# First attention scores in single PSUM banks with one maximum each, instead of in pairs of banks

## The edit

First scores go one unit at a time. Each unit is one matmul into one bank of a ring of four and one reduce over 448 scores, so an image has 175 reduces instead of 88. A unit may be written when the unit four before it has been reduced. The units of a turn are spread evenly over it, each sorted by its relative position among the second scores; a turn of 6 second scores has 6 to 7 first, one of 7 has 8 at most, and in a full turn a first score comes at the start and one at the end. The output matmuls and their scaling sit at place 5 of this order. The run-ahead (36 units) and the places of the token normalisation stay the same in units. The matmuls, their shapes and their number do not change.

```diff
@@ -337,37 +337,30 @@
             x = turns[k % NTURN][-1]
             return [(c, int(k < 0)) for c in range(NQ) if last_of[c] == x]
 
-        OUT_PLACE = {6: 3, 7: 3, 4: 2}
-
-
-        NP = -(-FP // 2)
-        AHEAD = 18
-        assert NP % 2 == 0 and AHEAD % 2 == 0 and NK * 4 % 2 == 0
-
-        jobs = [(0, u) for u in range(AHEAD, NP)] + [(1, u) for u in range(AHEAD)]
+        AHEAD = 36
+
+        jobs = [(0, u) for u in range(AHEAD, FP)] + [(1, u) for u in range(AHEAD)]
         NJ = len(jobs)
 
-        def pair_units(u):
-
-            return range(2 * u, min(2 * u + 2, FP))
-
-        def last_pair(c):
-
-            return (min(NK * 4 * (c + 1), FP) - 1) // 2
+        def last_unit(c):
+
+            return min(NK * 4 * (c + 1), FP) - 1
 
         def jobs_until(k):
 
             return -(-NJ * sum(scores_of[:k]) // sum(scores_of))
 
-        PLACES = {(6, 3): (1, 3, 5), (6, 4): (0, 2, 4, 6), (7, 3): (1, 3, 5), (7, 4): (1, 3, 5, 7)}
-
-        def jobs_at(k, place, last):
+        def turn_order(k, last=False):
 
             first, n = jobs_until(k), jobs_until(k + 1) - jobs_until(k)
-            at_ = PLACES[scores_of[k], n] if k < NTURN - 1 else (2,) * n
-            return [(first + i, *jobs[first + i]) for i in range(n) if at_[i] == place and not (last and jobs[first + i][0])]
-
-        MB = 4
+            order = [((i + 0.5) / n, 0, first + i) for i in range(n)]
+            order += [((i + 0.5) / scores_of[k], 1, i) for i in range(scores_of[k])]
+            order = [(("first", "second")[kind], i) for _, kind, i in sorted(order)]
+            order.insert(OUT_AT, ("out", 0))
+            return [(what, i) for what, i in order if not (what == "first" and last and jobs[i][0])]
+
+        OUT_AT = 5
+        MB, RB = 4, 4
 
         def turn(j, total, banks):
 
...
@@ -377,7 +370,7 @@
 
         row_turn = {}
         for c in range(1, NQ + 1):
-            need = jobs.index((0, last_pair(c)) if c < NQ else (1, last_pair(0))) + 1
+            need = jobs.index((0, last_unit(c)) if c < NQ else (1, last_unit(0))) + 1
             row_turn[1 + min(k for k in range(NTURN) if jobs_until(k + 1) >= need)] = c
 
         assert all(turns[k][-1] < (first_of + [NSTEP])[c] for k, c in row_turn.items()) and len(row_turn) == NQ
...
@@ -1253,15 +1245,13 @@
 
             def consume(b, p, u, j, done):
 
-                mine = pair_units(u)
-                t, k, at_ = mine[0] // NK, len(mine), MB + 2 * (j % 2)
+                t = u // NK
                 rows = tile_rows(t)
-                assert tile_rows(mine[-1] // NK) == rows
                 dve.wait_ge(att["score1"], done)
-                dve.tensor_reduce(mxp[0:rows, p, 2 * u:2 * u + k], ps[0:rows, at_:at_ + k, 0:KN], AX_X, ALU.max)\
+                dve.tensor_reduce(mxp[0:rows, p, u:u + 1], ps[0:rows, MB + j % RB, 0:KN], AX_X, ALU.max)\
                    .then_inc(att["ring"], 1)
-                c = mine[-1] // (4 * NK)
-                if u == last_pair(c):
+                c = t // 4
+                if u == last_unit(c):
                     k, rows = len(chunk_tiles(c)), tile_rows(4 * c)
                     dve.wait_ge(att["ring"], done)
                     at_ = 4 * ((NQ * p + c) % 2)
...
@@ -1308,20 +1298,21 @@
 
             def image_steps(b, p, first=False, last=False):
                 for k in range(NTURN):
-                    for place in range(scores_of[k] + 1):
-                        if place == OUT_PLACE[scores_of[k]]:
+                    for what, j in turn_order(k, last):
+                        if what == "out":
                             for c, late in chunk_ended(k - 2):
                                 if not (late and first):
                                     weighted(b - late, (p + late) % 2, c)
-                        for j, ahead, u in jobs_at(k, place, last):
+                        if what == "first":
+                            ahead, u = jobs[j]
                             consume(b + ahead, (p + ahead) % 2, u, j, b * NJ + AHEAD + j + 1)
                             if j == LN_AT:
                                 sum_slot(b)
-                            if j == LN_AT + 1:
+                            if j == LN_AT + 2:
                                 mean_slot(b)
-                            if j == LN_AT + 9:
+                            if j == LN_AT + 18:
                                 square_sum(b)
-                            if j == LN_AT + 10:
+                            if j == LN_AT + 20:
                                 variance_slot(b)
 
             for u in range(AHEAD):
...
@@ -1653,11 +1644,9 @@
                     pe.wait_ge(att["ring"], done)
                 if u == 0:
                     pe.wait_ge(att[f"load{p}"], b * 56 + 112 - 56 * p)
-                for n in pair_units(u):
-                    t, m = n // NK, n % NK
-                    last = pe.matmul(ps[:, MB + 2 * (j % 2) + n % 2, 0:KN], q2[p][0:96, T * t:T * t + T],
-                                     k2[p][0:96, KN * m:KN * m + KN], start=True, stop=True)
-                last.then_inc(att["score1"], 1)
+                t, m = u // NK, u % NK
+                pe.matmul(ps[:, MB + j % RB, 0:KN], q2[p][0:96, T * t:T * t + T], k2[p][0:96, KN * m:KN * m + KN],
+                          start=True, stop=True).then_inc(att["score1"], 1)
 
             def max_row(b, p, c, w, done=0):
 
...
@@ -1722,15 +1711,17 @@
             def image_steps(b, p, first=False, last=False):
                 for k in range(NTURN):
                     mine = [(x, i) for x in turns[k] for i in range(len(units[x]))]
-                    for place in range(scores_of[k] + 1):
-                        if place == OUT_PLACE[scores_of[k]]:
+                    for what, j in turn_order(k, last):
+                        if what == "out":
                             for c, late in chunk_ended(k - 2):
                                 if not (late and first):
                                     out_values(b - late, c)
-                        for j, ahead, u in jobs_at(k, place, last):
-                            produce(b + ahead, (p + ahead) % 2, u, j, b * NJ + AHEAD + j - 1)
-                        if place < scores_of[k]:
-                            second_scores(b, p, *mine[place], last)
+                        if what == "first":
+                            ahead, u = jobs[j]
+                            done = turn(j, AHEAD if first else NJ, RB)[1]
+                            produce(b + ahead, (p + ahead) % 2, u, j, b * NJ + AHEAD + done)
+                        if what == "second":
+                            second_scores(b, p, *mine[j], last)
                     for i, x in enumerate(turns[k - 1]):
                         if k:
                             key_sums(b, p, x, last)
...
@@ -1787,7 +1778,7 @@
             pe.wait_ge(s_clear2, 1)
             pe.wait_ge(prep["xcopy"], NK * G)
             for u in range(AHEAD):
-                produce(0, 0, u, u, u - 1)
+                produce(0, 0, u, u, u - RB + 1)
             max_row(0, 0, 0, 0)
             image_steps(0, 0, first=True)
             for i in range(B // 2 - 1):
```

More of the change, by code:

```diff
@@ L407, in place_of @@
             return w - int(last and w > row_unit[NQ])
-        LN_AT = 27
+        LN_AT = 54
         NX = -(-NT // 4)
@@ L661, in image_steps @@
                             tokens(b - late, (p + late) % 2, c)
-                    for place in range(scores_of[k] + 1):
[L663 to L667, removed]
+                    for what, j in turn_order(k):
+                        if what == "first" and j == LN_AT + 4:
+                            center_slot(b)
+                        if what == "first" and j == LN_AT + 26:
+                            normalize_slot(b, p)
             image_steps(0, 0, first=True)
```

## The computation

```python
def _L1_attn_ref(x, Wq, bq, Wk, bk, Wv, bv):
    q = jnp.einsum('bsd,de->bse', x, Wq) + bq
    k = jnp.einsum('bsd,de->bse', x, Wk) + bk
    v = jnp.einsum('bsd,de->bse', x, Wv) + bv
    d = x.shape[-1]
    scores = jnp.einsum('bqd,bkd->bqk', q, k) / jnp.sqrt(jnp.asarray(d, x.dtype))
    attn = jax.nn.softmax(scores, axis=-1)
    out = jnp.einsum('bqk,bkd->bqd', attn, v)
    return out + x
...
t = t + _L1_attn_ref(_ln_t(t), ...)   # t is (16, 3136, 32)
```

## The kernel as it stood

| | us |
|---|---|
| time, median of 3 | 2875.22 |
| span of the profiled execution | 2864.1 |
| full attention, 16 images | about 860 to 2790 of the span |
| PE busy, whole span | 2715.3 (95%) |
| DVE busy, whole span | 2279.2 (80%) |
| ACT busy, whole span | 2075.1 (72%) |
| L1261 DVE, maximum of a pair | x1408, 1454.7 busy, 354.1 idle before it |
| L902 ACT, exponential | x2464, 1268.9 busy, 347.2 idle before it |
| L1658 PE, first scores | x2800, 771.6 busy, 357 ns each |
| L1685 PE, second scores | x2800, 818.5 busy, 356 ns each |
| L1708 PE, key sums | x7328, 666.6 busy, 456 ns each |

### Its profile

The page is one execution under the profiler, slowest core; times in us unless marked ns, Lnnn a source line. Parts: engine busy times, 40 slices in busy tenths (PEclk is TensorE's granted clock), DMA queues, the critical chain, the costliest instruction groups (busy, mean ns, idle before and its releaser), DMA issues.

```text
span 2864.1 us, 60666 instructions
## 1 busy us (share of the span) xinstructions
PE 2715.3 (95%) x25297; PEld 1265.9 (44%) x25297; DVE 2279.2 (80%) x2943; ACT 2075.1 (72%) x3927; POOL 621.5 (22%) x506
## 2 busy tenths in 40 slices
PE   4899999999689999999999999999999999999987
PEld 3455555555333434434344343443444434444337
DVE  4899999999388788787887877878788787887844
ACT  4688889888547777777777777777777777777762
POOL 0566666666001010110100101101011010110100
PEclk6899999999879999999999999999999999999997
DMA  3000000000480101011010110101101001010003
GB/s 99 7 24 19 25 19 24 19 24 24 174 251 1 24 1 24 1 24 24 1 24 2 22 24 1 24 9 16 24 1 24 15 10 24 1 24 1 1 1 92
DMA packets 92580, 82.21 MB, mean 29 GB/s; under 512 B 61108, under 2 KB 82197, under 8 KB 91285
## 3 DMA queue, kind: packets, MB, share of 16 engines
q1 hardware_dynamic: 92085, 78.29, 10.4%
q10 hardware_dynamic: 224, 0.07, 0.0%
HBM read 39.60 MB, written 32.11 MB: 25 GB/s over the span
## 4 chain that ended last, share of the span: by engine, by line
PE 84%; ACT 7%; DVE 5%; issue 2%; DMA 1%; SPq 1%; POOL 0%; POOLq 0%; ACTq 0%; DVEq 0%
PE ps L1685 21%; PE ps L1658 19%; PE ps L1708 19%; PE ps L1718 3%; PE ps L1487 3%; DVE arena L1150 3%; PE ps L1506 2%; PE ps L1670 2%; PE ps L1479 2%; PE ps L1497 2%; PE ps L1518 2%; ACT arena L882 1%; PE ps L1763 1%; ACT arena L734 1%; PE ps L1534 1%
## 5 line engine op out<-in xcount | busy, mean ns | idle before, releaser
L1261 DVE TENSOR_REDUCE arena<-ps 128x2 f32<-128x896 f32 (+1 forms) x1408 | 1454.7, 1078 | 354.1 <-PE ps L1658 354.0
L902 ACT ACTIVATE arena<-ps 128x512 f32<-128x512 f32 (+1 forms) x2464 | 1268.9, 602 | 347.2 <-PE ps L1685 333.8
L1685 PE MATMUL ps<-arena 97*128 97x512 f16 x2800 | 818.5, 356 | 10.8 <-ACT arena L902 1.2
L1658 PE MATMUL ps<-arena 96*128 96x448 f16 x2800 | 771.6, 357 | 11.1 <-DVE arena L1251 8.6
L1708 PE MATMUL ps<-arena 128*32 128x512 f32 (+2 forms) x7328 | 666.6, 456 | 0.7 <-DVE arena L1283 0.7
L1685 PEld LDWEIGHTS ps<-arena 97*128 97x128 f16 x2800 | 251.1, 99 | 441.1 <-ACT arena L902 183.6
L1708 PEld LDWEIGHTS ps<-arena 128*32 128x32 f32 x7328 | 238.0, 109 | 406.7 <-ACT arena L902 200.7
L631 POOL TENSOR_TENSOR tok<-arena,tok 128x128 f32<-128x128 f32 (+1 forms) x112 | 47.6, 425 | 1540.1 <-DVE arena L1283 1540.1
L1658 PEld LDWEIGHTS ps<-arena 96*128 96x128 f16 x2800 | 226.7, 99 | 286.3 <-DVE arena L1261 101.5
L576 POOL TENSOR_TENSOR arena<-arena 113x784 f32<-113x784 f32 x128 | 192.6, 1505 | 156.5 <-DVE arena L1126 156.5
L571 POOL TENSOR_TENSOR arena<-arena 113x784 f32<-113x784 f32 x128 | 192.6, 1505 | 86.0 <-DVE arena L1115 85.9
(11 more groups left out here) (184 smaller groups left out, 2520.7 us busy)
## 6 DMA issues: line engine op xcount, KB each, us to landing
arena<-qk_scratch SPq DMA_DIRECT2D x96, 196.0 KB, 4.0
qk_scratch<-arena SPq DMA_DIRECT2D x16, 448.0 KB, 5.2
arena<-ximg SPq DMA_DIRECT2D x16, 400.0 KB, 7.0
arena<-in_x SPq DMA_DIRECT2D x4, 1568.0 KB, 10.8
xa_scratch<-arena SPq DMA_DIRECT2D x32, 196.0 KB, 1.9
res_scratch<-arena SPq DMA_DIRECT2D x32, 196.0 KB, 2.0
arena<-xa_scratch SPq DMA_DIRECT2D x4, 1568.0 KB, 8.3
arena<-res_scratch SPq DMA_DIRECT2D x4, 1568.0 KB, 12.0
```

The lines of the kernel that those rows point to most:

```text
L902: act.activation(pk[0:rows, x % DEPTH, QC * m:QC * m + n], ps[0:rows, w % SB, 0:n], ACT.Exp, scale=float(C) ** -0.5).then_inc(att["exp"], 1)
L1261: dve.tensor_reduce(mxp[0:rows, p, 2 * u:2 * u + k], ps[0:rows, at_:at_ + k, 0:KN], AX_X, ALU.max)\
L1658: last = pe.matmul(ps[:, MB + 2 * (j % 2) + n % 2, 0:KN], q2[p][0:96, T * t:T * t + T], k2[p][0:96, KN * m:KN * m + KN], start=True, stop= ...
L1685: last = pe.matmul(ps[:, bank, at_ % QC:at_ % QC + chunk_cols(c)], k2[p][0:97, T * t:T * t + T], q2[p][0:97, QC * c:QC * c + chunk_cols(c) ...
```

## Forecast, written ahead of the run

It took VectorE and its ring of pairs to bound the kernel: 104 us busy plus 10 idle is 114 us an image, 116 with pile-ups, against 120. Saving 64 us over 16 images gave 2,812 us, range 2,770 to 2,890.

## Measured

Change in run time: -1.1%.

The kernel changed takes 2842.27 us, the median of 4 runs (2840.39 to 2846.14), against 2874.06 us for the kernel before in the same session (4 runs, 2869.75 to 2876.68). The ratio is 0.9893, with a 95% interval of 0.9879 to 0.9907: 31.8 us, or 1.1%, faster. The forecast was 2812 us, a gain of 63 us. Its own profiled execution has a span of 2840.8 us, 23.3 us less than that of before.

What follows compares the result with a forecast made beforehand.

Steps and rivals of the forecast that it cites:

- the ring of pairs against VectorE's 1.01 us a pair: In full attention, VectorE's 1.01 us a pair was claimed to set the score part of a turn, five pairs in 5.07.
- 104 plus 10 us an image: VectorE's forecast busy time with single reduces, up from 97, plus its forecast idle time, down from 22; 114 us together.
- TensorE's rate: In the score part, four scores would take TensorE 0.80 us without waits; pairs started 0.99 us apart.
- each such period: From one pair's start to the next on TensorE, 0.99 us, of which about 0.2 us was claimed as a wait.
- The idle term: VectorE, running dry in the key sums, was to idle 0.4 us a turn, 10 us an image instead of 22.
- the strongest way to the other side: Second scores' ring of three still holds TensorE, VectorE's idle stays, 7 us an image are paid: 2,985 us; slower 0.18.
- Half of the idle gain: Milder case of the second scores' ring holding TensorE: only half of VectorE's idle gain comes, about 2,890 us.
- The base: Full attention before the change: 1,100 pair reduces in 1,500 us, so an image of 88 pairs takes 120 us.
- The price of single reduces: On VectorE, a single in a run costs 0.55 us; 175 are 96 us an image against 89 for 88 pairs.
- the three reasons given: A single is ready 0.2 us sooner, comes first after the key sums (0.2 us more), and the ring refills singly.

## Afterwards

### Why the prediction was right in its direction and wrong in its size

**The main cause of the measured 31.8 us.** TensorE stands still for about half as long as before behind two full rings of PSUM banks. Two engines work behind it in the attention: VectorE takes maxima of first scores and ScalarE exponentials of second ones, and TensorE's program, fixed in its order, stops whenever either ring is full. With both engines given less work the kernel before took 2810.77 us in place of 2871, so 60 to 65 us of it were such waits. The kernel changed is 31 to 35 us above the same floor (2807.0 us with both engines given less work).

The distances from one start to the next on TensorE say which ring it was. They are summed here over 1000 to 2500 us of each trace and given per image; what they are longer than in the run of the same order with both engines given less work is waiting:

| us an image | from a score to a first score | waiting in it | from a score to a second score | waiting in it | period |
|---|---|---|---|---|---|
| kernel before | 35.1 | 1.7 | 29.3 | 1.9 | 118.8 |
| single reduces and banks, old order | 34.3 | 0.9 | 29.8 | 2.3 | 118.5 |
| kernel changed | 32.9 | 0.3 | 30.5 | 1.4 | 117.0 |
| old order, both engines given less work | 33.4 | | 27.4 | | 115.1 |
| new order, both engines given less work | 32.6 | | 29.1 | | 114.8 |

So the change took away most of the waiting for VectorE (1.7 to 0.3 us) and some of that for ScalarE (1.9 to 1.4, besides 0.3 for the row of maxima, which takes a bank of the same ring). Neither part of it does this alone. Single reduces and single banks in the old order took 2866.03 us (ratio 0.998): more than half of what was no longer waited for VectorE was waited for ScalarE, since that order sends it second scores two by two. All 2.3 us of that waiting stand ahead of a second score that follows another; where it follows a first score the distance is the same as in the run without the waits (13.8 us an image). The new order with pair reduces took 2976.34 us (1.0369): there the waiting for VectorE grew to 10 us an image, from which we read that an even alternation needs banks that come free one at a time. The maxima cut short say the same by themselves: they gave back 18 us in the kernel before and under 5 in the kernel changed.

**The step that failed.** The prediction took "the ring of pairs against VectorE's 1.01 us a pair" as what sets the score part of a turn, and made the new time out of VectorE's busy time and idle time: 104 plus 10 us an image. VectorE's ring did hold TensorE, but for 1.7 of 118.8 us, and it was one of two. With maxima over 368 keys in place of 448, some 200 us less of work in all, the kernel before gained 18 us (2853.41 us) and the kernel changed nothing that can be told from noise (2837.71 us). VectorE's idle time was forecast as a cause and is a remainder: it fills whatever period the others set. The prediction did price TensorE's rate, 0.80 us for four scores against the 0.99 measured, but put no term for it in the sum. The 0.2 us of waiting in "each such period" came from one of the slowest turns of its kind; over 88 periods it would be 18 us an image, and all waits together were under 4. With the floor at about 2810 us, the 63 us forecast was all of the waits that there were; the change would have had to remove every one.

**The idle term.** VectorE's idle time was to fall from 22 to 10 us an image, by 0.4 us a turn. It fell from 21.8 to 15.4. First scores do come first after the key sums and are ready sooner, as argued, but the second scores' ring of three banks fills by the end of the turn and holds TensorE. With exponentials over 416 of 512 columns, and whole maxima, the kernel changed took 2815.86 us: some 26 of its 35 us of waits are ScalarE's. This ring was named as the strongest way to the other side; it took away part of the gain, and not all of it. Half of the idle gain was priced there at about 2,890 us, a loss. Half of it is what came, 6.4 us, but the busy time rose by 5.4 us and not by 7, and the rest of VectorE's idle time fell by 0.7 us: 1.7 us an image less, a gain.

**The base.** The 1,100 reduces of the window were divided by 88, but in that count an image has only 87; its last unit is a single in a group of its own. By full pairs the period was 118.8 us, not 120. Measured from 120, the forecast of 116 us an image was a gain of 4; from 118.8 it is one of 2.8, or 45 us. The image takes 117.1 us now. By these periods the gain is 27 us where 64 were forecast: 19 of the 37 between them are this slip (16 times 1.2 us), and 18 are the image that ended at 117.1 us and not at 116.

**What held.** The price of single reduces, nearly: 0.55 us in a run was forecast, and one starts every 0.53 us. VectorE's busy time rose by 5.4 us an image, where 7 was forecast. The Trainium skill, "VectorE: DVE Perf Modes", section "The TRN2 errata — SBUF-src ops pay a fixed extra latency per instruction", gives 120 cycles and one an element for a read from PSUM; an estimate by it, at the 0.96 GHz it gives, is 592 ns for 448 elements and 1058 ns for 896. The trace has means of 615 and 1084 ns, some 25 ns more. In a run reduces overlap, so by the page alone 175 singles instead of 88 pairs would have been priced too high, at an estimated 10 us more an image where 5.4 was measured. The direction held, and for one of the three reasons given, the ring that refills in steps of one: in the even order, banks released in pairs made it 3.7% slower. That a first score comes first after the key sums was not needed, since with second scores in the lead the kernel took 2836.97 us, no more than the kernel changed. What the single banks needed beside them was not in the prediction: the old order sent second scores two by two into ScalarE's ring. With the single banks in place, the order alone made 2866.03 into 2842.27 us, and in the old order two second scores took up to 0.60 us where nothing but a full ring kept them from 0.43.

**What stays open.** Beyond what exponentials over 416 columns remove, the kernel changed has some 9 us of waits that go with shorter maxima. One wait for VectorE can be named: once an image the token normalisation's reduce of 0.97 us stands ahead of VectorE's maxima, and the turn with it took 3.33 us (to 1494.80) where its like take 2.82, by estimate 8 us in 16 images:

```profile
1494.51 0.36 PE L1648 MATMUL ps<-arena 96*128 96x448 f16 x1 [0.34 <-DVE arena L1251]
```

Whether that time would come back if this reduce stood elsewhere was not run, nor was the kernel before with its exponentials alone cut short, so how its 60 to 65 us divide between the rings rests on the distances in the table. Which part of the alternation counts most, the spacing of second scores or the first score at the turn's start, was only half answered: with a second score in the lead, except where a chunk opens, it is faster still (2826.43 us).

### What to carry to other kernels

Before pricing a change by an engine's busy plus idle time, find the floor of each engine that could set the pace, by the distance from start to start where nothing waits, and the number of instructions; the gain can't exceed the distance to the highest floor. A run with the suspected engine's work cut short tells what it holds up by itself, and one with all suspects cut short what they hold up together. Where one engine in fixed order feeds two rings, relieving one moves part of the waiting to the other, and a finer order needs buffers released as finely: with coarse releases it cost 3.7% here. Judge a wait by all turns of a window, not by one turn of the timeline. Count instructions per period from groups whose members are all of one shape.

### What the runs showed of the hardware that was not expected

VectorE and ScalarE start an instruction on PSUM before the one ahead has ended, VectorE 0.08 us before and ScalarE 0.11 to 0.13: seven maxima of 448 took 3.81 us with 0.61 for one, so 0.53 us apart; eight of 368 took 3.67 us with 0.53 for one, 0.45 us apart; seven exponentials of 512 columns took 3.49 us with 0.61 for one, 0.48 apart, and seven of 416 took 2.97 us with 0.52 for one, 0.41 apart. Shorter by 80 elements, VectorE's interval fell by 0.08 us.

Going from FP16 scores into FP32 key sums and back costs TensorE time with every group. Within a group one step follows another after 0.43 us (weights at 1504.49 and 1504.92 in the kernel changed), but groups of one, two and three steps took 0.57, 1.00 and 1.43 us up to the next score, so 0.14 us each beyond their steps, and the first key sum starts 0.28 us behind a first score where another score starts 0.19 us behind it.

The rows behind these, first the kernel changed, then the run with both engines relieved:

```profile
1501.62 3.81 DVE L1251 TENSOR_REDUCE arena<-ps 128x1 f32<-128x448 f32 x7 [0.50 <-PE ps L1648]
...
1504.49 0.12 PEld L1697 LDWEIGHTS ps<-arena 128*32 128x32 f32 x2 [0.30 <-ACT arena L894]
1504.92 0.15 PEld L1697 LDWEIGHTS ps<-arena 128*32 128x32 f32 x6 [0.31 <-issue]
```

```profile
1500.76 3.67 DVE L1252 TENSOR_REDUCE arena<-ps 128x1 f32<-128x368 f32 x8 [0.74 <-PE ps L1649]
...
1501.04 2.97 ACT L895 ACTIVATE arena<-ps 128x416 f32<-128x416 f32 x7 [1.62 <-PE ps L1675]
```
